# Routing matrices with the token tile innermost, f16 operands throughout, and an earlier store of the gates

### What does this kernel compute?

```python
x = x + tanh(g_xattn) * xattn(layernorm(x), ctx)     # 8 x 256 tokens, D=256, 8 heads, causal
xt = layernorm(x)                                    # 2048 tokens
topv, topi = top_k(xt @ Wg.T, 2)                     # 8 experts, 2 per token
w = softmax(topv)
h = silu(xt @ W1[e].T + b1[e]) * (xt @ W2[e].T + b2[e])   # F = 512, for the chosen experts
x = x + tanh(g_ffn) * sum over the 2 experts of w * (h @ W3[e].T + b3[e])
```

### Which lines change?

The one-hot matrices change their layout: the token tile becomes the innermost axis (in chunks of 8 for `hot_lo`), so that the broadcast axis of each comparison is no longer the innermost. The operands that were f32 (`hi_f`, `lo_f`, the token numbers) get f16 copies, except the block numbers in the first comparison of `hot_blk`. The iota `io16` is written out 8 times at setup. TensorE reads each weight tile with a step of 8 elements (16 bytes). The store of the early gates is issued ahead of the last load of biases. A few small f32 tiles move into `x2T`.

```diff
-        hot_lo = [carve(region_x, TOPK * EARLY_T * P, F16).rearrange("p (s c) -> p s c", c=P)]
+        hot_lo = [carve(region_x, TOPK * EARLY_T * P, F16).rearrange("p (n c s) -> p n c s", c=P, s=CHUNK)]
...
-        hot_blk = [carve(region_x, TOPK * EARLY_T * EARLY, F16).rearrange("p (s c) -> p s c", c=EARLY)]
+        hot_blk = [carve(region_x, TOPK * EARLY_T * EARLY, F16).rearrange("p (c s) -> p c s", c=EARLY)]
...
             biases(3, 5)
+            gates(0)
             sp.wait_ge(pv_mm, B * HG)
             biases(5, E)
-            gates(0)
...
-                            left = hot_lo[0][:, k * EARLY_T + j, :]
+                            left = hot_lo[0][:, (k * EARLY_T + j) // CHUNK, :, (k * EARLY_T + j) % CHUNK]
...
-                            left = hot_lo[1][:, k * (NT - EARLY_T) + j - EARLY_T, :]
+                            left = hot_lo[1][:, 0, :, k * (NT - EARLY_T) + j - EARLY_T]
...
-                        mm = pe.matmul(out_cols, left, hot_blk[part][:, k * tiles + j, :], start=(k == 0 and j == 0),
+                        mm = pe.matmul(out_cols, left, hot_blk[part][:, :, k * tiles + j], start=(k == 0 and j == 0),
...
-            dve.tensor_copy(io16[:, :], cst[:, C_IO:C_IO + P])
+            dve.tensor_copy(io16[:, :, :], cst[:, C_IO:C_IO + P].unsqueeze(2).to_broadcast([P, P, CHUNK]))
+            dve.tensor_copy(tok16[:, :], cst[:, C_TOK:C_BLK])
...
-                dve.tensor_tensor(hot_blk[part], cst[:, C_BLK:C_BLK + w].unsqueeze(1).to_broadcast([P, n, w]),
-                                  hi_f[:, 0:n].unsqueeze(2).to_broadcast([P, n, w]), ALU.is_equal).then_inc(rv, 1)
+                dve.tensor_tensor(hot_blk[part], cst[:, C_BLK:C_BLK + w].unsqueeze(2).to_broadcast([P, w, n]),
+                                  hi16[:, 0:n].unsqueeze(1).to_broadcast([P, w, n]), ALU.is_equal).then_inc(rv, 1)
...
-                                  cst[:, tok:tok + n].unsqueeze(2).to_broadcast([P, n, w]), ALU.mult).then_inc(rv, 1)
-
-            def hot_rows(dst, first, n):
-
-                dve.tensor_tensor(dst, io16[:, :].unsqueeze(1).to_broadcast([P, n, P]),
-                                  lo_f[:, first:first + n].unsqueeze(2).to_broadcast([P, n, P]), ALU.is_equal,
+                                  tok16[:, tok:tok + n].unsqueeze(1).to_broadcast([P, w, n]), ALU.mult).then_inc(rv, 1)
+
+            def hot_rows(dst, cols, first, n):
+
+                dve.tensor_tensor(dst[:, :, cols], io16[:, :, cols],
+                                  lo16[:, first:first + n].unsqueeze(1).to_broadcast([P, P, n]), ALU.is_equal,
                                   ).then_inc(hot_done, 1)
```

### What did one profiled run look like?

The page is one execution under the profiler, slowest core; times in us unless marked ns, Lnnn a source line. Parts: engine busy times, 40 slices in busy tenths (PEclk is TensorE's granted clock), DMA queues, the critical chain, the costliest instruction groups (busy, mean ns, idle before and its releaser), DMA issues. The chain is left out here.

```text
span 385.2 us, 8837 instructions
## 1 busy us (share of the span) xinstructions
PE 308.5 (80%) x2870; PEld 216.9 (56%) x2892; DVE 276.0 (72%) x605; ACT 204.0 (53%) x334; POOL 206.1 (53%) x162
## 2 busy tenths in 40 slices
PE   0667779797887887616999999999999999999710
PEld 0445557575665675403566666666666666666510
DVE  3645789787989887896976989966666666666610
ACT  3346779777977878403355655444444444444310
POOL 6125749575957676105355556545555565555331
PEclk9958999989999999875999999999999999999985
DMA  7965555837474667872134324324433223233210
GB/s 254 271 188 106 187 158 174 218 113 219 140 189 151 188 151 222 282 272 56 57 84 83 58 37 63 59 43 59 61 63 58 48 44 57 47 55 48 30 14 0
DMA packets 29253, 44.35 MB, mean 115 GB/s; under 512 B 6592, under 2 KB 23104, under 8 KB 28832
## 3 DMA queue, kind: packets, MB, share of 16 engines
q1 hardware_dynamic: 21728, 34.38, 30.0%
q0 software_dynamic: 7488, 9.48, 15.3%
HBM read 29.06 MB, written 9.37 MB: 100 GB/s over the span
## 5 line engine op out<-in xcount | busy, mean ns | idle before, releaser
L781 PE MATMUL ps<-ffn_w_hi,xn 128*128 x312 | 100.3, 383 | 0.3 <-ACT xn L590 0.3
L736 POOL DMA_INDIRECT out<-y_out,scatter_rows x24 | 38.3, 1597 | 40.6 <-issue 19.8
L781 PE MATMUL ps<-ffn_w_lo,xn 128*128 x156 | 59.8, 384 | 0.0
L726 POOL DMA_INDIRECT region_x<-token_rows,gather_rows x39 | 40.3, 1034 | 35.1 <-DMA token_rows<-region_q 13.7
L781 PE MATMUL ps<-ffn_w_hi,region_w 128*128 x312 | 57.5, 273 | 2.0 <-DVE region_w L1536 1.5
L655 POOL TENSOR_TENSOR ffn_w_lo<-region_w,ffn_w_hi 128x1024 f32 (+1 forms) x22 | 47.3, 2156 | 10.1 <-ACT region_w L453 10.0
L1523 DVE SCALAR_TENSOR_TENSOR region_w<-ps,region_a 128x512 f32<-128x512 f32 x78 | 50.2, 686 | 0.3 <-issue 0.3
L781 PEld LDWEIGHTS ps<-ffn_w_hi,xn 128*128 128x128 f16 x312 | 30.9, 99 | 33.9 <-issue 2.2
L584 ACT ACTIVATE region_w<-ps 128x512 f16<-128x512 f32 x39 | 23.3, 596 | 48.1 <-PE ps L1024 48.1
L781 PE MATMUL ps<-ffn_w_lo,region_w 128*128 x156 | 42.5, 273 | 0.0
L1519 DVE COPY slot_gate<-region_x 128x1 f32 x39 | 6.0, 153 | 48.7 <-PE ps L781 48.3
(11 more groups left out here) (171 smaller groups left out, 705.9 us busy)
## 6 DMA issues: line engine op xcount, KB each, us to landing
region_w<-in_wffn SPq DMA_DIRECT2D x24, 512.0 KB, 4.3
region_a<-region_q SPq DMA_DIRECT2D x48, 128.0 KB, 3.4
region_a<-in_bffn SPq DMA_DIRECT2D x2, 1920.0 KB, 7.4
region_a<-in_y SPq DMA_DIRECT2D x8, 256.0 KB, 3.7
out<-region_x SPq DMA_DIRECT2D x8, 256.0 KB, 4.9
token_rows<-x2h SPq DMA_DIRECT2D x8, 256.0 KB
region_x<-in_x SPq DMA_DIRECT2D x1, 1792.0 KB, 10.3
region_a<-in_bffn SPq DMA_DIRECT2D x1, 1280.0 KB, 6.3
```

The costliest lines, as they stand in the source:

```text
L726: pool.indirect_dma_start(xg[q], None, table, bass.IndirectOffsetOnAxis(ap=idx_g[:, i:i + 1], axis=0),).then_inc(xg_in[q], 16)
L736: pool.indirect_dma_start(out_flat[0:known, :], bass.IndirectOffsetOnAxis(ap=idx_s[:, i:i + 1], axis=0), yo[place(i)], None, bounds_check= ...
L781: mm = pe.matmul(dst, left(a, k), right(c, k), start=(n == 0), stop=(n == 3 * kts - 1))
```

### How long did it take before?

| | us |
|---|---|
| median of the runs | 389.74 |
| profiled execution, its own time | 387.13 |
| span of its profile | 385.2 |
| TensorE busy in the span | 308.5 (80%) |
| VectorE busy in the span | 276.0 (72%) |
| TensorE busy from 165.00 to 172.00 us | 1.11 of 7.00 |
| TensorE busy from 172.00 to 186.00 us | 8.91 of 14.00, granted clock 0.66 |
| TensorE busy from 196.00 to 240.00 us | 43.19 of 44.00, granted clock 1.00 |
| store of the gates, issue to landing | 8.5 |
| VectorE idle before 24.00 us, after the setup copies | 2.95 |

### Faster or slower?

Change in run time: -0.81%.

The changed kernel takes 387.45 us (median of 15 runs, 383.62 to 389.83), the kernel before, on the same chip, 389.64 us (15 runs, 388.25 to 391.92). The ratio is 0.9919 with a 95% interval of 0.9892 to 0.9946: a gain of 3.2 us, between 2.1 and 4.2, which is clear of the noise and under 1%. The two medians differ by 2.2 us, within this interval. One run of the changed kernel, at 389.83 us, is left out of the ratio as disturbed. The profiled execution took 386.24 us, with a span of 384.3.

A forecast was written before the change was run, and what follows sets the result against it. TensorE's wait for the first expert block was taken as the bound: gates, then indices, then the context product. Its start at 172.9 instead of 176.3 gives 3.4 us, the late routing nothing: 386.2 us, range 383.4 to 389.6.

The forecast's parts named there:

- What bounds the start of the expert blocks: First gather: gates' landing binds, then indices at 168.3; TensorE's first transposes then wait for VectorE's context product, ending at 172.7.
- without any gain of the comparisons: First expert transposes: if the comparisons gain nothing, the context product holds them at 174.1 and only about 2.2 us come.
- The size of the comparisons: Three VectorE one-hot comparisons ahead of the indices: 3.49 us, 1.16 each, fall by 1.4 us with f16 throughout.
- The landing of the gates: Early gates' store, moved about 3 us ahead and out from behind the last biases' data: lands near 167, no longer binds.
- the late routing's savings lie under a busy TensorE and bring nothing: Late routing, behind the first expert block: TensorE is busy there, so shorter operations gain no time.
- the way to the other side: Late table's 32 matmuls: 16-byte-step weights load 0.25 us slower each, costing 8 us, about 394 us; slower by over 1%: 0.05.
- Whatever the first block gains should reach the end: From the first expert block on, TensorE is busy almost without a gap, so the 3.4 us gained there should last.
- The setup copies: Setup on VectorE: the larger copies fit into 2.95 us of its idle time.

### Why was the prediction right, and where a step of it was off?

The time fell by 3.2 us (2.1 to 4.2), and the main cause is that the store of the gates no longer holds the first gather: with the store's new place alone the kernel gained 2.5 us (ratio 0.9937, 0.9914 to 0.9959). With the layout and the f16 operands alone it was slower (1.0057, 1.0022 to 1.0091). The two parts don't simply add up: the product of the two ratios is 0.9994, the whole change stands at 0.9919. At the first transposes of the expert blocks the shorter comparisons pay only together with the store: counted from the VectorE copy of the last early logits, these start at 18.93 us with both and at 20.60 with the store alone, but at 22.93 with the comparisons alone and at 22.70 before. Whether the comparisons still add to the store at the end isn't shown by the times, since the interval of the whole change (0.9892 to 0.9946) overlaps that of the store alone.

- **What bounds the start of the expert blocks.** The prediction said that the gates' landing held the first gather, behind it the indices, and that the first transposes of TensorE would end up waiting for VectorE's context product. All three showed: the releaser of the gather changed from the store to the indices with the store moved alone, and in the changed kernel the transposes started 0.15 us after the context product. The distance between the last two was wrong: the gather was to start just after the indices, with its data 1.2 us ahead of the context product. It started 1.00 us after them, and in another run with the same code up to there the profile names the gather's data as what the transposes waited for, so the two end almost together. That cost nothing. The order of waits was right, and with it the 2.1 us that the store brings by itself at the transposes (2.2 were said, without any gain of the comparisons).
- **The size of the comparisons.** 1.4 us off was the sum, from a copy of as many f16 elements that took 0.68 us. They took 0.63 each, 1.60 us off, and the second `hot_blk` operation, which the sum left out, gave 0.2 more. So the transposes came 3.77 us earlier, where 3.4 were said.
- **The landing of the gates.** About 167 was said, from a store that leaves the last biases' data behind it. In the changed kernel it landed at 169.55, 14.2 us from the copy of the last early logits, where 167 would have been 13.4. It took 7.4 us from issue to landing, not much less than the 8.5 of before. It was still behind the first two loads of biases, of 1,920 KB each, which took 7.7 us to land themselves (the median of the two), so it probably waited for their data; no run took them away. This cost nothing only because the indices came 0.2 us later still: the two waits now end almost together.
- **The step that failed: "the late routing's savings lie under a busy TensorE and bring nothing", with no price for the strided weights in the sum.** Strided loads stood only as the way to the other side, at 0.25 us for each of 32 matmuls. They were real: a load took 170 ns instead of 96, and the late table 1.92 us instead of 0.82, or 0.034 us more for each matmul. The savings did bring something: before, TensorE waited for the late comparisons ahead of this table, and without that wait it came to the table 0.36 us sooner. So the table's stage cost 0.74 us, where the sum had nothing.
- **"Whatever the first block gains should reach the end."** Of 3.77 us at the transposes 3.36 were left ahead of the late table. The loss of 0.4 fits the granted clock, which stayed at half speed for 6.0 us behind the start of the transposes instead of 5.2, and which differs between executions of the same code (5.3 in another). Behind the table 2.62 were left, and 2.61 at TensorE's last wait. So the trace has 2.6 us where 3.4 were forecast. That the time of the runs came closer, with 3.2 us, is in part luck: their interval, 2.1 to 4.2, holds both.
- **The setup copies.** They were to fit into 2.95 us of idle VectorE, and they did, nearly to the end: the copies and the scaling behind them ended at 23.20 and the next operation of the attention loop started at 23.32, with almost none of the idle time left. In two other runs with these copies 1.31 and 0.60 us of it were left. GpSimd paid a little: its next operation waited 0.39 us for that scaling, where before it followed at once.
- **VectorE's time in the late stage.** It isn't as free as the averages suggest: with the late table's weights packed again by VectorE, about 4.5 us of additional work (three copies of 1.08 us, and 1.3 us more for the late rows) made TensorE wait 1.8 us longer, ahead of the late ranks and of the late table.

The Trainium skill, "SBUF — State Buffer", section "Door 1: The DMA port swizzle", says that memory lines have 16 bytes and that accesses pay for each new line that they cross to. The trace agrees in direction: at a step of exactly 16 bytes the load took 170 ns instead of 96, and a VectorE comparison that read at that step took 1.03 us for 512 elements, where the kernel before took 0.64 with the same axis innermost and the operand packed.

What stays open: why the layout alone measured 2.2 us slower (0.9 to 3.5) where its trace accounts for 1.1, and whether the step of the moving operand makes the rest of the late table's time.

### What carries over to other kernels?

Where several waits end close together, list them in their order before putting a price on one: a shorter computation was worth nothing while a 48 KB store behind 5 MB of loads was the last to land, and worth 1.7 us at the next stage's start once the store had moved. A layout that suits one engine is read by another: price the strided weight loads on the engine without idle time, even for 32 small matmuls. To win such a cost back with copies takes an engine that has idle time at that very place, and not only on the average: here 4.5 us of copies and slower comparisons on VectorE cost TensorE 1.8 us of waiting to shorten a table by 0.65.

### What was not expected of the hardware?

The setup cast of 56 elements took 1.18 us, where the cast of 1,024 ahead of it took 0.69. The timelines of VectorE and GpSimd after:

```profile
21.16 0.69 DVE L1223 CAST io<-constants 128x1024 f16<-128x1024 f32 x1
21.77 1.18 DVE L1224 CAST tok<-constants 128x56 f16<-128x56 f32 x1
```

```profile
21.57 1.32 POOL L668 TENSOR_TENSOR region_a<-xn,region_a 128x512 f16<-128x512 f32 x1 [1.51 <-ACT region_a L461]
```

A GpSimd operation, from 21.57 to 22.89, lies over it and ends as the cast does (22.95); before, that operation took 1.16 us. The two other runs with this cast show the same, 1.17 and 1.18 us beside the same operation at 1.32. It looks as if the GpSimd operation had to wait for the end of the first cast, and the second cast for the GpSimd operation; no run tried it with GpSimd idle. The Trainium skill, "SBUF — State Buffer", section "SBUF: two separate sides", says that GpSimd and some VectorE operations share a pair of ports, which one of them holds for a whole instruction; the 1.18 us beside a GpSimd operation agree with that.
